# Eighteen of 32 wide up units as halves between expert blocks, four chains of blocks instead of five, the rows as the held matrix, and the slot list by one-hot products

## The chip, the cores and the metric

The kernel runs on all 8 cores of one Trainium2 chip. The cores do not talk to each other: each takes 1024 of the 8192 tokens (and a halo of 144 for attention) and holds its own copy of every weight. The metric is the device time in microseconds of the slowest core.

## The reference, cut to what matters

One layer: banded attention with a layer norm, then a mixture of experts with a layer norm. The part that matters here:

```python
x_lat = x @ fc1_w.T                                    # 1024 latent columns
h = relu2(einsum('tl,eil->eti', x_lat, w1))            # 32 experts, inner size 1024
h = h * cw.T[:, :, None]                               # weight of the token's 8 experts, else 0
y_lat = einsum('eti,eli->tl', h, w2)
routed = y_lat @ fc2_w.T
shared = relu2(x @ shared_up_w.T) @ shared_down_w.T    # inner size 4096
return shared + routed
```

relu2 is the square of the relu. Each token takes the best 8 experts out of two of four groups; the kernel computes only those.

## The kernel before, in words

**Stages of a core.** Attention (to 375 us), the output projection with the layer norm and the gate (to 549), `fc1` (to 612), then **the up stage**, **the expert stage**, and a tail: shared down product, sum over the 8 experts, `fc2`, layer norm.

**Up stage** (lines 524 to 537, 612 to 917 us). 32 wide units: `up(g)` multiplies one 128-column slice of `shared_up_w` (`ups`, four buffers, 1 MB of f32 read and cast on the way) with all 1024 tokens, as two halves of 16 matmuls of 128x512. ScalarE takes relu and square, SyncE writes the result to `d_inter`. Beside it VectorE works out the routing (`routing`): the rank of each token within its expert, and from it `widx` (for each block, the row of the weight table, or an index out of bounds where the block needs no new weights). The lists that say which token fills which slot of which block go through HBM: 64 scatters (`send`, line 1148) into `d_meta`, and one read back into `meta_i` (line 1270), from which VectorE makes `rowi` (line 1011).

**Blocks and chains.** A core's 8192 assignments are put into 95 blocks of 128 slots, sorted by expert; an expert has 2 or 3 blocks here, and some 14 to 17 blocks at the end are empty. `block_of(o)` deals them to five chains of 19 consecutive blocks: the o-th block computed is block `19*(o%5) + o//5`. A chain has one buffer for w1 and one for w2 (`w1h[c]`, `w2h[c]`). `load_w1(o+5)` is issued when block o is done with the buffer; where `widx` is out of bounds the DMA moves nothing. So a real load happens at the start of a chain and at each change of expert in it: 35 on core 2, 34 on core 0. A round below is one block of each chain.

**Order within a block** (TensorE, lines 539 to 584): `first(o)` (64 matmuls, w1 held, 128 columns of rows moving), `x_transp(o+1)` (8 transposes of gathered rows, from `xg`, which must have landed), `second(o-1)` (16 matmuls of 128x512). `xT`, `hT` and the accumulators of `second` are doubled, `ysb` threefold, `xg` sixfold.

**GpSimd** issues, all in one queue and in this order, for each block: two loads for w1 (`load_w1(o+5)`), the gather of rows (`rows(o+6)`), the scatter of the result (`y_send(o-1)`), and the load for w2 (`load_w2(o+4)`).

## Time and profile before

| | us |
|---|---|
| median of 3 runs (2286.22 to 2327.03) | 2303.64 |
| the profiled execution | 2289.03 |
| its span on the slowest core, core 2 | 2287.0 |
| spans of the cores | 2218.0 to 2287.0 |
| TensorE busy, core 2 | 1872.1 (82%) |

A page has one row per engine and 40 slices of the span; a group of instructions is told with its count, its busy time and the mean of one. On TensorE a mean is longer than the step from one matmul to the next, as they overlap; the step is read from a timeline.

### The profile page before, as it was taken

The numbers are of one execution on the slowest core, as the hardware profiler recorded it, in microseconds if no ns is written. First come the engines' busy times: TensorE is split into PE (matmuls) and PEld (weight loads), VectorE is DVE, ScalarE is ACT, GpSimd is POOL, SyncE is SP. The second block draws the span as 40 slices with busy tenths as digits, with TensorE's granted clock in tenths as the row PEclk, the third lists the DMA queues.
The fourth block names the chain that finished last, engine by engine and source line by source line (L and its number), as shares of the span: only waits on it lengthen the run. The fifth ranks groups of instructions, "written<-read, shape, count | busy, mean of one in ns | idle before, by whom it ended". The sixth has DMA issues, their size and how long they took to land.

```text
span 2287.0 us, 36734 instructions; the slowest of 8 cores (2218.0 to 2287.0 us)
## 1 busy us (share of the span) xinstructions
PE 1872.1 (82%) x13976; PEld 1074.3 (47%) x13976; DVE 762.9 (33%) x1283; ACT 481.4 (21%) x951; POOL 644.9 (28%) x717
## 2 busy tenths in 40 slices
PE   5998987999999766688787786888788778549978
PEld 2444443555444222566465463656466554224433
DVE  0466665443330000222222221223132221166548
ACT  0444443111232121212122121222122110000001
POOL 2011110000003740455454453545365340000000
PEclk9999997999999788899899898989899889869989
DMA  9687872446165899999869599995998999989953
GB/s 158 105 128 119 127 128 74 122 136 130 42 113 96 135 153 180 191 235 214 181 128 187 123 205 179 202 206 122 222 185 183 189 192 255 269 201 234 218 120 147
DMA packets 118121, 373.62 MB, mean 163 GB/s; under 512 B 43160, under 2 KB 45736, under 8 KB 104256
## 3 DMA queue, kind: packets, MB, share of 16 engines
q0 software_dynamic: 85744, 284.04, 66.6%
q1 hardware_dynamic: 32208, 87.24, 11.8%
q8 instruction: 117, 1.92, 0.4%
q14 instruction: 52, 0.43, 0.1%
HBM read 1005.13 MB, written 94.01 MB: 481 GB/s over the span
## 4 chain that ended last, share of the span: by engine, by line
PE 48%; DMA 29%; issue 7%; another core or an unknown queue 6%; DVE 6%; POOL 2%; ACT 1%; DVEq 0%; ACTq 0%; POOLq 0%; SPq 0%
PE P L556 9%; PE P L571 8%; DMA w2h<-w,widx 8%; PE P L533 8%; DMA w1h<-w1c,widx 7%; DMA ys<-y 6%; PE P L449 5%; PE P L356 4%; DMA ups<-up 3%; DVE ysum L1031 3%; PE P L489 2%; PE P L628 2%; DMA x0b<-xkv 2%; PE P L341 2%
## 5 line engine op out<-in xcount | busy, mean ns | idle before, releaser
L556 PE MATMUL P<-xT,w1h 128*128 128x128 bf16 x6080 | 386.1, 224 | 75.5 <-issue 40.5
L571 PE MATMUL P<-w2h,hT 128*128 128x512 bf16 x1520 | 386.9, 412 | 72.4 <-DMA w2h<-w,widx 67.1
L556 PEld LDWEIGHTS P<-xT,w1h 128*128 128x128 bf16 x6080 | 365.0, 101 | 113.1 <-issue 94.4
L533 PE MATMUL P<-x1b,ups 128*128 128x512 bf16 x1024 | 245.1, 398 | 58.2 <-DMA ups<-up 31.4
L597 PE MATMUL P<-dnp,interb 128*128 128x512 bf16 x1024 | 227.3, 385 | 66.3 <-DVE acc L1045 54.7
L571 PEld LDWEIGHTS P<-w2h,hT 128*128 128x128 bf16 x1520 | 154.0, 105 | 268.5 <-issue 135.7
L765 ACT ACTIVATE rt<-P 128x512 f32<-128x512 f32 x190 | 112.6, 597 | 767.8 <-PE P L556 442.5
L1065 DVE TENSOR_SCALAR ysb<-P,meta_i 128x1024 f32<-128x1024 f32 x95 | 121.9, 1283 | 451.8 <-DMA y<-ysb,meta_i 311.7
L1022 DVE TENSOR_TENSOR hT<-rt 128x512 bf16<-128x512 f32 x190 | 128.7, 690 | 300.2 <-ACT rt L765 292.7
L533 PEld LDWEIGHTS P<-x1b,ups 128*128 128x128 bf16 x1024 | 102.1, 101 | 200.6 <-issue 94.2
L1163 POOL DMA_INDIRECT y<-ysb,meta_i x95 | 102.4, 1078 | 327.8 <-DVE ysb L1065 312.1
L597 PEld LDWEIGHTS P<-dnp,interb 128*128 128x128 bf16 x1024 | 101.2, 99 | 192.5 <-issue 76.2
L1031 DVE TENSOR_REDUCE ysum<-ys 128x512 bf16<-128x4096 f32 x16 | 114.2, 7144 | 129.5 <-DMA ys<-y 129.5
L356 PE MATMUL P<-x0b,wqh 128*128 128x512 bf16 x512 | 145.7, 380 | 0.0
L1131 POOL DMA_INDIRECT w1h<-w1b,widx x95 | 97.7, 1029 | 135.3 <-PE P L556 67.6
L449 PE MATMUL P<-wo,ao 128*128 128x512 bf16 x512 | 115.8, 386 | 0.0
L1155 POOL DMA_INDIRECT xg<-xl,rowi x95 | 95.2, 1003 | 55.1 <-issue 28.6
L1142 POOL DMA_INDIRECT w2h<-w,widx x95 | 100.0, 1053 | 28.9 <-issue 28.0
L1135 POOL DMA_INDIRECT w1h<-w1c,widx x95 | 94.1, 990 | 31.1 <-issue 31.1
L543 PE MATMUL P<-ident,xg 128*128 128x128 bf16 x760 | 68.1, 224 | 41.9 <-issue 30.7
L757 ACT ACTIVATE xT<-P 128x1024 bf16<-128x1024 bf16 x95 | 96.9, 1020 | 16.9 <-PE P L543 10.6
L678 ACT ACTIVATE sc<-sc,col 128x272 f32<-128x272 f32 x128 | 66.8, 522 | 155.9 <-DVE col L955 155.9
(159 smaller groups left out, 1678.5 us busy)
## 6 DMA issues: line engine op xcount, KB each, us to landing
ys<-y SPq DMA_DIRECT2D x16, 2048.0 KB, 19.4
w1b<-w1a POOLq DMA_DIRECT2D x32, 512.0 KB, 12.7
ups<-up POOLq DMA_DIRECT2D x32, 512.0 KB
dnp<-dn POOLq DMA_DIRECT2D x32, 512.0 KB, 11.4
wqh<-wq POOLq DMA_DIRECT2D x16, 512.0 KB, 5.9
wo<-wo POOLq DMA_DIRECT2D x16, 512.0 KB, 8.2
xr<-xres SPq DMA_DIRECT2D x8, 1024.0 KB, 5.2
x<-xr SPq DMA_DIRECT2D x8, 1024.0 KB, 5.5
```

What stands on the lines that cost most here:

```text
L356: ins = t.matmul(bank(b), wqh[sl][:, fc * 128:(fc + 1) * 128], x0b[:, fc * TH + 128 + wi * 512:fc * TH + 640 + wi * 512], start=(fc == 0), ...
L449: ins = t.matmul(bank(b), ao[:, c * 1024 + tt * 128:c * 1024 + tt * 128 + 128], wo[:, c * 2048 + ch * 512:c * 2048 + ch * 512 + 512], star ...
L533: ins = t.matmul(bank(b), ups[g % 4][:, c * 128:(c + 1) * 128], x1b[:, c * 1024 + wi * 512:c * 1024 + wi * 512 + 512], start=(c == 0), sto ...
L556: ins = t.matmul(bank(b)[:, (mi % 4) * 128:(mi % 4) * 128 + 128], w1h[c][:, lc * 1024 + mi * 128:lc * 1024 + mi * 128 + 128], xT[o % 2][:, ...
L571: ins = t.matmul(pairof(b)[:, wi * 512:wi * 512 + 512], hT[o % 2][:, ic * 128:(ic + 1) * 128], w2h[c][:, ic * 1024 + wi * 512:ic * 1024 + ...
L597: ins = t.matmul(bank(dn_bank(tt)), interb[:, (8 * ig + i) * 1024 + tt * 128: (8 * ig + i) * 1024 + tt * 128 + 128], dnp[n % 4][:, (i % 4) ...
L765: s.activation(rt[hb][:, :], bank(b), AF.Relu).then_inc(done[b], 1)
L1022: v.tensor_mul(hT[o % 2][:, hb * 512:hb * 512 + 512], rt[hb][:, :], rt[hb][:, :]).then_inc(s_ht, 1)
L1031: v.reduce_sum(ysum[:, n * 512:n * 512 + 512], ys8[n % 2][:, :].rearrange("p (j c) -> p c j", j=8), axis=AX.X).then_inc(s_ysum, 1)
L1065: v.tensor_single_scalar(ysb[o % NYB][:, :], pairof(b)[:, :], meta_f[:, 2 * k + 1:2 * k + 2], ALU.mult).then_inc(done[b], 1)
L1142: g.indirect_dma_start(out=w2h[c][:, :], out_offset=None, in_=d_w2, in_offset=bass.IndirectOffsetOnAxis(ap=widx[:, k:k + 1], axis=0), boun ...
L1163: g.indirect_dma_start(out=d_y8, out_offset=bass.IndirectOffsetOnAxis(ap=meta_i[:, 2 * k:2 * k + 1], axis=0), in_=ysb[o % NYB][:, :], in_o ...
```

## The change: what it does

- **Up units** 0 to 13 stay ahead of the experts, 18 are moved behind: as 36 halves, one after `second(o-1)` in 36 of the first 90 blocks (`halves(o)`). `ups` has three buffers, not four, `ist` two, not four. GpSimd loads the matrix of unit g+3 in the block's turn, behind `load_w2`.
- **Chains**: four of 24 blocks (the last of 23); 95 blocks as before. Each load is now issued four blocks ahead.
- **Rows held**: `first` holds a 128x128 piece of `xT` and moves w1, 512 columns at a time: 16 matmuls for 64. The result has rows as partitions, so 8 transposes (`h_transp`) of `hq` and one copy by ScalarE to `hT` are added.
- **Buffers**: `xT`, `hT` single, one pair of banks for `second`, `ysb` two, `xg` three.
- **Slot list**: instead of scatters through HBM, 64 pairs of VectorE operations make one-hot matrices, and 64 matmuls of 128x475 sum them into one bank (`table`), spread over halves 12 to 27; `slotid`, `slotw` and `rowi` are made from it.
- The loads of expert matrices ahead of block 0 begin at unit 7, not 20. The loads for the tail begin at block 92, not 91 (`interb`), and behind block 91, not 90 (`dnp`).

GpSimd, the turn of one block. Before, in the fourth chain's turn (names: `w1h3` is chain 3's w1, `xg3` the fourth row buffer):

```order
L1131 DMA w1h3_120<-w1b,widx_51 128x2048
L1135 DMA w1h3_120<-w1c,widx_51 128x6144
L1155 DMA xg3_130<-xl,rowi_52 128x1024
L1163 DMA y8<-ysb2_141,meta_i_53 8192x1024
L1142 DMA w2h2_124<-w2,widx_51 128x8192
```

Of the change, a turn with an up unit in it, and the start of the next:

```order
L1205 DMA w1h0_133<-w1b,widx_51 128x2048
L1209 DMA w1h0_133<-w1c,widx_51 128x6144
L1223 DMA xg2_146<-xl,rowi_52 128x1024
L1231 DMA y8<-ysb1_148,slotid_53 8192x1024
L1216 DMA w2h3_140<-w2,widx_51 128x8192
L1240 DMA ups0_85<-up 128x2048
```

The order is the same; what moved is the distance: the gather of a turn was for the sixth block on and is now for the third.

TensorE, the blocks. Before:

```order
L556 MATMUL P0<-xT0_133,w1h4_121 128x128 x64
L543 MATMUL P1<-ident_43,xg5_132 128x128 x8
L571 MATMUL P3<-w2h3_125,hT1_136 128x512 x16
L556 MATMUL P0<-xT1_134,w1h0_117 128x128 x64
L543 MATMUL P1<-ident_43,xg0_127 128x128 x8
```

Of the change:

```order
L587 MATMUL P0<-w1h1_134,xT_141 128x512 x16
L575 MATMUL P1<-ident_43,xg0_144 128x128 x8
L611 MATMUL P2<-w2h0_137,hT_142 128x512 x16
L558 MATMUL P3<-x1b_84,ups0_85 128x512 x16
L599 MATMUL P1<-ident_43,hq_143 128x128 x8
L587 MATMUL P0<-w1h2_135,xT_141 128x512 x16
```

A block has gained 8 transposes and, in 36 of them, half an up unit; the transposes of the next rows still stand ahead of `second`.

GpSimd, the loads ahead of block 0 in the change (`ups` of units 12 to 15):

```order
L1240 DMA ups0_85<-up 128x2048
L1216 DMA w2h2_139<-w2,widx_51 128x8192
L1240 DMA ups1_86<-up 128x2048
L1240 DMA ups2_87<-up 128x2048
L1223 DMA xg0_144<-xl,rowi_52 128x1024
```

Three pairs of expert matrices now stand ahead of the matrix of unit 13 in the queue; before, they stood between units 20 and 31.

```diff
@@ -28,9 +28,10 @@
 NG = NH * NQT
 NUP = 32
 
-NCH = 5
-NS = 19
-NB = NCH * NS
+NCH = 4
+NS = 24
+NB = 95
+NDENSE = 14
 NBP = 96
 BIGW = 1 << 20
...
+
+
+def halves(o):
+
+    n = 2 * (NUP - NDENSE)
+    a, b = min(n, -(-o * n // 90)), min(n, -(-(o + 1) * n // 90))
+    return range(2 * NDENSE + a, 2 * NDENSE + b)
 
 
...
-    HB = [AX0 + 32768, CE, CE + 32768, AX0, CE + 65536]
+    r_lh = sb("r_lh", [128, 128], F32, RB + 25216)
+    r_v5 = sb("r_v5", [128, 5 * 64], F32, RB + 25728)
+    r_w = sb("r_w", [128, 192], F32, RB + 27008)
+    r_wb = sb("r_wb", [128, 64], BF16, RB + 27776)
+    r_tab = sb("r_tab", [128, 5 * NB], F32, RB + 27904)
+    assert 27904 + 20 * NB <= 32768
+    NTB = 8
+    one_p = [sb(f"one_p{i}", [128, 128], BF16, UB + 20480 + 256 * i)
+             for i in range(NTB)]
+    one_b = [sb(f"one_b{i}", [128, 5 * NB], BF16, VB + 960 * i)
+             for i in range(NTB)]
+
+    HB = [CE, CE + 32768, AX0, AX0 + 32768]
     w1h = [sb(f"w1h{c}", [128, 8192], BF16, HB[c]) for c in range(NCH)]
     w2h = [sb(f"w2h{c}", [128, 8192], BF16, HB[c] + 16384) for c in range(NCH)]
-    XR = AX0 + 65536
-    NXG = 6
-    xgoff = [XR + 32768 + 2048 * i for i in range(3)] + [XR + 2048 * i for i in range(3)]
-    xg = [sb(f"xg{i}", [128, 1024], BF16, xgoff[i]) for i in range(NXG)]
-    xT = [sb(f"xT{i}", [128, 1024], BF16, XR + 6144 + 2048 * i) for i in range(2)]
-    hT = [sb(f"hT{i}", [128, 1024], BF16, XR + 10240 + 2048 * i) for i in range(2)]
-    rt = [sb(f"rt{i}", [128, 512], F32, XR + 14336 + 2048 * i) for i in range(2)]
-    NYB = 3
-    ysb = [sb(f"ysb{i}", [128, 1024], F32, XR + 18432 + 4096 * i) for i in range(NYB)]
-    assert 18432 + 4096 * NYB <= 32768 and XR + 32768 + 6144 <= LIMIT
+    xT = sb("xT", [128, 1024], BF16, UB + 20480)
+    hT = sb("hT", [128, 1024], BF16, UB + 22528)
+    hq = sb("hq", [128, 1024], BF16, UB + 24576)
+    NXG = 3
+    xg = [sb(f"xg{i}", [128, 1024], BF16, UB + 26624 + 2048 * i) for i in range(NXG)]
+    NYB = 2
+    ysb = [sb(f"ysb{i}", [128, 1024], F32, VB + 4096 * i) for i in range(NYB)]
+    assert UB + 26624 + 2048 * NXG <= AX0 and VB + 4096 * NYB <= LIMIT
...
+        def table(n0, n1):
+            if n0 == 0:
+                take("4", ("tab",))
+            for n in range(n0, n1):
+                t.wait_ge(s_one, 2 * n + 2)
+                ins = t.matmul(bank("4")[:, 0:5 * NB], one_p[n % NTB][:, :],
+                               one_b[n % NTB][:, :], start=(n == 0), stop=(n == 63))
+                if n < 63:
+                    ins.then_inc(s_oneu, 1)
+                else:
+                    ins.then_inc(full["4"], 1)
+
+        def up_half(n):
+            g, wi = n // 2, n % 2
+            b = "0123"[n % 4] if g < NDENSE else "67"[wi]
+            if wi == 0:
+                t.wait_ge(s_up[g % 3], 16 * (g // 3 + 1))
+            take(b, ("up", g, wi))
+            for c in range(DC):
+                ins = t.matmul(bank(b), ups[g % 3][:, c * 128:(c + 1) * 128],
+                               x1b[:, c * 1024 + wi * 512:c * 1024 + wi * 512 + 512],
+                               start=(c == 0), stop=(c == DC - 1))
+            ins.then_inc(full[b], 1)
+
+        for n in range(2 * NDENSE):
+            if n == 2:
                 positions()
-            t.wait_ge(s_up[g % 4], 16 * (g // 4 + 1))
-            for wi in range(2):
-                b = "0123"[(2 * g + wi) % 4]
-                take(b, ("up", g, wi))
-                for c in range(DC):
-                    ins = t.matmul(bank(b), ups[g % 4][:, c * 128:(c + 1) * 128],
-                                   x1b[:, c * 1024 + wi * 512:c * 1024 + wi * 512 + 512],
-                                   start=(c == 0), stop=(c == DC - 1))
-                ins.then_inc(full[b], 1)
+            if n >= 12:
+                table(4 * (n - 12), 4 * (n - 12) + 4)
+            up_half(n)
...
             t.wait_ge(s_w1[c], 32 * (s + 1))
             evicted(("xT", o))
+            take("0", ("h", o, 0))
+            take("1", ("h", o, 1))
+            for lc in range(MC):
+                for hb in range(2):
+                    ins = t.matmul(bank("01"[hb]),
+                                   xT[:, lc * 128:(lc + 1) * 128],
+                                   w1h[c][:, lc * 1024 + hb * 512:lc * 1024 + hb * 512 + 512],
+                                   start=(lc == 0), stop=(lc == MC - 1))
+                    if lc == MC - 1:
+                        ins.then_inc(full["01"[hb]], 1)
+
+        def h_transp(o):
+            take("3", ("hT", o))
             for hb in range(2):
-                b = "01"[hb]
-                take(b, ("h", o, hb))
-                for mi in range(4 * hb, 4 * hb + 4):
-                    for lc in range(MC):
-                        ins = t.matmul(bank(b)[:, (mi % 4) * 128:(mi % 4) * 128 + 128],
-                                       w1h[c][:, lc * 1024 + mi * 128:lc * 1024 + mi * 128 + 128],
-                                       xT[o % 2][:, lc * 128:(lc + 1) * 128],
-                                       start=(lc == 0), stop=(lc == MC - 1))
-                ins.then_inc(full[b], 1)
+                t.wait_ge(s_hq, 2 * o + hb + 1)
+                for i in range(4 * hb, 4 * hb + 4):
+                    ins = t.transpose(bankh("3")[:, i * 128:(i + 1) * 128],
+                                      hq[:, i * 128:(i + 1) * 128], ident[:, :])
+            ins.then_inc(full["3"], 1)
...
             if o > 0:
                 second(o - 1)
+            for n in halves(o):
+                up_half(n)
+            h_transp(o)
...
+            for n in halves(o):
+                s.wait_ge(s_hq, 2 * o + n % 2 + 1)
+                if n > halves(o)[0] + 1:
+                    s.wait_ge(s_ib, n - 1)
+                up_out(n)
+            b = produced(s, ("hT", o))
+            s.activation(hT[:, :], bankh(b), AF.Copy).then_inc(done[b], 1)
...
+        for n in range(64):
+            if n >= NTB:
+                v.wait_ge(s_oneu, n - NTB + 1)
+            v.tensor_single_scalar(one_p[n % NTB][:, :], cst[:, C_IO:C_IO + 128],
+                                   r_lh[:, n:n + 1], ALU.is_equal).then_inc(s_one, 1)
+            v.scalar_tensor_tensor(
+                one_b[n % NTB][:, :].rearrange("p (c b) -> p c b", c=5),
+                kk[:, 0:NB].unsqueeze(1).to_broadcast([128, 5, NB]),
+                r_lh[:, 64 + n:65 + n],
+                r_v5[:, 5 * n:5 * n + 5].unsqueeze(2).to_broadcast([128, 5, NB]),
+                ALU.is_equal, ALU.mult).then_inc(s_one, 1)
+        b = produced(v, ("tab",))
...
+        for i in range(NXG):
             v.memset(xg[i][:, :], 0.0).then_inc(s_xgz, 1)
-        v.wait_ge(s_meta, 16)
-        v.tensor_single_scalar(rowi[:, 0:NB], meta_i[:, :].rearrange("p (k c) -> p c k", c=2)
-                               [:, 0], 3, ALU.arith_shift_right).then_inc(s_rowi, 1)
-        produced(v, ("up", NUP - 1, 1))
-        for i in range(3, NXG):
-            v.memset(xg[i][:, :], 0.0).then_inc(s_xgz, 1)
+        v.tensor_single_scalar(rowi[:, 0:NB], slotid[:, 0:NB], 3,
+                               ALU.arith_shift_right).then_inc(s_rowi, 1)
...
-        for u in range(NUP):
-            if u >= 4:
-                produced(g, ("up", u - 4, 1))
-            elif u == 0:
-                produced(g, ("wo", NQT - 1, 3))
-            g.dma_start(ups[u % 4][:, :], d_up[u]).then_inc(s_up[u % 4], 16)
-            if u == 18:
-                g.wait_ge(s_msrc, 1)
-                g.wait_ge(s_nometa, 16)
-            if 18 <= u < 26:
-                for x in range(8 * (u - 18), 8 * (u - 18) + 8):
-                    send(x)
-            if u == 20:
+        def load_up(u):
+            if u >= 3:
+                produced(g, ("up", u - 3, 1))
+            g.dma_start(ups[u % 3][:, :], d_up[u]).then_inc(s_up[u % 3], 16)
+
+        produced(g, ("wo", NQT - 1, 3))
+        for u in range(NDENSE + 3):
+            load_up(u)
+            if u == 7:
                 g.wait_ge(s_widx, 1)
-                g.wait_ge(s_pc, 16 * NPC)
+                produced(g, ("fc1", NQT - 1, 1))
+                load_w1(0)
+            if u == 8:
+                load_w2(0)
+            if u == 9:
                 load_w1(1)
-            if u == 22:
+            if u == 10:
                 load_w2(1)
-            if u == 24:
+            if u == 11:
                 load_w1(2)
-            if u == 26:
+            if u == 12:
                 load_w2(2)
-            if u == 28:
-                load_w1(0)
-            if u == 29:
-                load_w2(0)
-            if u == 30:
+            if u == 14:
+                g.wait_ge(s_rowi, 1)
+                for i in range(2):
+                    g.wait_ge(s_xlo[i], 16 * (NQT // 2))
+                g.wait_ge(s_xgz, NXG)
+                for o in range(NXG):
+                    rows(o)
                 load_w1(3)
-            if u == 31:
+            if u == 15:
                 load_w2(3)
-        g.wait_ge(s_rowi, 1)
-        for i in range(2):
-            g.wait_ge(s_xlo[i], 16 * (NQT // 2))
-        g.wait_ge(s_xgz, 3)
-        for o in range(3):
-            rows(o)
-        produced(g, ("up", NUP - 1, 1))
-        for i in range(4):
-            g.wait_ge(s_io[i], 16 * (NUP // 4))
-        load_w1(4)
-        load_w2(4)
-        g.wait_ge(s_xgz, NXG)
-        for o in range(3, NXG):
-            rows(o)
         for o in range(NB):
             produced(g, ("h", o, 1))
             if o + NCH < NB:
                 load_w1(o + NCH)
             if o + NXG < NB:
-                produced(g, ("xT", o))
                 rows(o + NXG)
             if o > 0:
                 y_send(o - 1)
                 if o - 1 + NCH < NB:
                     load_w2(o - 1 + NCH)
-            if o == NB - NCH:
+            if o == NB - 4:
...
-            o = NB - NCH + 1 + ig // 2
+            o = NB - 3 + ig // 2
```

## Rows read from the trace of the kernel before

**Rows 1.** Cores: span, clock.
```profile
core 0: 2226.4 us, clock 0.928
...
core 2: 2287.0 us, clock 0.919
```

**Rows 2.** Engines by stretch, core 2; each engine: busy us (instructions).
```profile
core 2: us, PE busy (x) PEld busy (x) DVE busy (x) ACT busy (x) POOL busy (x), PEclk, DMA share, GB/s
612.00:753.00 141.00, 136.52 (x628) 61.06 (x627) 29.07 (x54) 45.85 (x75) 32.76 (x41) 0.98 0.53 100
753.00:917.00 164.00, 108.95 (x413) 41.65 (x411) 1.12 (x2) 32.52 (x54) 61.08 (x66) 0.80 0.97 159
921.00:1909.00 988.00, 802.90 (x8352) 561.25 (x8352) 244.95 (x283) 200.94 (x285) 474.43 (x462) 0.91 0.90 185
1206.00:1280.00 74.00, 49.51 (x514) 34.67 (x511) 12.70 (x15) 12.44 (x18) 28.05 (x27) 0.86 1.01 181
```

**Rows 3.** Timeline, TensorE, one block back to back.
```profile
1573.83 3.74 PE L556 MATMUL P<-xT,w1h 128*128 128x128 bf16 x64
1577.41 0.61 PE L543 MATMUL P<-ident,xg 128*128 128x128 bf16 x8
1577.85 3.62 PE L571 MATMUL P<-w2h,hT 128*128 128x512 bf16 x16
1581.31 0.89 PE L556 MATMUL P<-xT,w1h 128*128 128x128 bf16 x13
```

**Rows 4.** Waits, 920 to 1910: us in total, times, longest.
```profile
DVE ysb L1065 <- DMA y<-ysb,meta_i: 299.3, 28, 23.2
...
PE P L571 <- DMA w2h<-w,widx: 67.1, 13, 9.2
...
PE P L556 <- issue: 40.5, 76, 1.4
PE P L543 <- issue: 30.7, 51, 1.3
...
PE P L556 <- DMA w1h<-w1c,widx: 24.9, 7, 5.5
...
PE P L543 <- DMA xg<-xl,rowi: 10.9, 2, 6.5
...
PE P L571 <- issue: 4.6, 8, 1.1
```

**Rows 5.** Chain of waits: start, us, what.
```profile
921.31 0.99 POOL w1h L1131
...
925.20 25.12 DMA xg<-xl,rowi
```

**Rows 6.** Chain of waits, 1336 to 1396.
```profile
1345.17 1.01 POOL y L1163
...
1346.48 48.12 DMA w2h<-w,widx
1394.60 0.45 issue
1395.06 1.36 PE P L571 x3
```

**Rows 7.** Timeline, GpSimd's issues of one block.
```profile
1341.28 0.99 POOL L1131 DMA_INDIRECT w1h<-w1b,widx  x1 [1.32 <-remote]
1342.57 0.99 POOL L1135 DMA_INDIRECT w1h<-w1c,widx  x1 [0.30 <-issue]
1343.86 1.00 POOL L1155 DMA_INDIRECT xg<-xl,rowi  x1 [0.30 <-issue]
1345.17 1.01 POOL L1163 DMA_INDIRECT y<-ysb,meta_i  x1 [0.30 <-issue]
1346.48 1.02 POOL L1142 DMA_INDIRECT w2h<-w,widx  x1 [0.31 <-issue]
```

**Rows 8.** Timeline, GpSimd, up units: each issue waits for a finished unit.
```profile
640.83 0.53 POOL L1174 DMA_DIRECT2D ups<-up  x1 [6.38 <-PE P L533]
647.74 0.53 POOL L1174 DMA_DIRECT2D ups<-up  x1 [6.38 <-PE P L533]
```

**Rows 9.** By tile w1h, core 0: min/median/max ns, first and last start.
```profile
L556 PE MATMUL P<-xT,w1h x6080: 216/219/314, 920.8 to 1843.3; 128*128 128x128 bf16 x197
```

**Rows 10.** By tile w2h, core 0.
```profile
L571 PE MATMUL P<-w2h,hT x1426: 376/379/634, 936.9 to 1850.0; 128*128 128x512 bf16 x179
```

**Rows 11.** By tile w2h, core 2.
```profile
L571 PE MATMUL P<-w2h,hT x1520: 376/379/634, 936.9 to 1908.7; 128*128 128x512 bf16 x190
```

**Rows 12.** Groups by line and shape, VectorE, 611 to 660: busy, mean ns.
```profile
L883 DVE TENSOR_TENSOR r_big<-cst,r_n 128x1024 f32<-128x1024 f32 x3 | 3.7, 1226 | 0.3
...
L1009 DVE MEMSET xg<- 128x1024 bf16 x3 | 2.7, 912 | 0.7 <-DVE msrc_i L926 0.3 <-issue 0.3
...
L899 DVE TENSOR_TENSOR r_val<-r_pos,r_n 128x256 f32<-128x256 f32 x1 | 0.4, 426 | 0.1
...
L893 DVE TENSOR_SCALAR r_n<-r_n,cst 128x96 f32<-128x96 f32 x1 | 0.3, 269 | 0.1
```

**Rows 13.** Timeline, SyncE, the tail.
```profile
1891.63 30.75 SPq L1280 DMA_DIRECT2D interb<-inter  x2
1922.63 7.12 SPq L1286 DMA_DIRECT2D acc<-x  x1
1929.95 101.36 SPq L1294 DMA_DIRECT2D ys<-y  x6
```

**Rows 14.** Groups by line, whole span: busy, mean ns, idle before.
```profile
L765 ACT ACTIVATE rt<-P 128x512 f32<-128x512 f32 x190 | 112.6, 597 | 767.8 <-PE P L556 442.5
L1065 DVE TENSOR_SCALAR ysb<-P,meta_i 128x1024 f32<-128x1024 f32 x95 | 121.9, 1283 | 451.8 <-DMA y<-ysb,meta_i 311.7
L1022 DVE TENSOR_TENSOR hT<-rt 128x512 bf16<-128x512 f32 x190 | 128.7, 690 | 300.2 <-ACT rt L765 292.7
...
L757 ACT ACTIVATE xT<-P 128x1024 bf16<-128x1024 bf16 x95 | 96.9, 1020 | 16.9 <-PE P L543 10.6
```

More of the change, by code:

```diff
@@ L195, in pairof @@
         return P[int(b[0]) // 2]
-    REGIONS = [str(i) for i in range(8)] + ["45", "67"]
+    REGIONS = [str(i) for i in range(8)] + ["45"]
     def sem(name):
@@ L217, in build_nc @@
     s_xlo = [sem("s_xlo0"), sem("s_xlo1")]
-    s_up = [sem(f"s_up{i}") for i in range(4)]
-    s_io = [sem(f"s_io{i}") for i in range(4)]
-    s_nometa = sem("s_nometa")
-    s_send = sem("s_send")
-    s_meta = sem("s_meta")
+    s_up = [sem(f"s_up{i}") for i in range(3)]
+    s_io = [sem("s_io0"), sem("s_io1")]
     s_pc = sem("s_pc")
@@ L256, in build_nc @@
     s_rl = sem("s_rl")
-    s_ht = sem("s_ht")
+    s_hq = sem("s_hq")
     s_ysum = sem("s_ysum")
@@ L763, in scalar_prog @@
                 if o > 0:
-                    s.wait_ge(s_ht, 2 * o + hb - 1)
+                    s.wait_ge(s_hq, 2 * o + hb - 1)
+                s.wait_ge(s_ib, halves(o).start)
                 s.activation(rt[hb][:, :], bank(b), AF.Relu).then_inc(done[b], 1)
@@ L907, in routing @@
         step(v.tensor_single_scalar(s2, s0, 7, ALU.arith_shift_right))
-        step(v.scalar_tensor_tensor(addr[:, :], s1, float(NB), s2, ALU.mult, ALU.add))
+        step(v.tensor_copy(r_lh[:, 0:64], s1))
+        step(v.tensor_copy(r_lh[:, 64:128], s2))
         def tke(ap):
@@ new lines, in routing @@
+        v5 = r_v5[:, :].rearrange("p (x c) -> p x c", c=5)
+        step(v.tensor_copy(v5[:, :, 0:2],
+                           cst[:, C_HILO:C_HILO + 128].rearrange("p (x c) -> p x c", c=2)))
+        for i in range(3):
+            w = r_w[:, 64 * i:64 * i + 64]
+            step(v.tensor_copy(r_wb[:, :], w))
+            step(v.tensor_copy(v5[:, :, 2 + i:3 + i], r_wb[:, :].unsqueeze(2)))
+            if i < 2:
+                step(v.tensor_tensor(r_w[:, 64 * i + 64:64 * i + 128].unsqueeze(2),
+                                     w.unsqueeze(2), v5[:, :, 2 + i:3 + i], ALU.subtract))
@@ new lines, in routing, with part @@
+        b = produced(v, ("tab",))
+        v.tensor_copy(r_tab[:, :], bank(b)[:, 0:5 * NB]).then_inc(done[b], 1)
+        read_out(v, ("tab",))
+        def part(i):
+            return r_tab[:, NB * i:NB * i + NB]
+        step(v.scalar_tensor_tensor(part(0), part(0), 64.0, part(1), ALU.mult, ALU.add))
+        step(v.tensor_single_scalar(part(1), part(1), 0.5, ALU.is_le))
+        step(v.scalar_tensor_tensor(part(0), part(1), float(NOTOKEN + 1), part(0),
+                                    ALU.mult, ALU.add))
@@ L930, in vector_prog @@
+        step(v.tensor_scalar(slotid[:, 0:NB], part(0), 1.0, None, ALU.subtract))
+        step(v.tensor_tensor(part(2), part(2), part(3), ALU.add))
+        step(v.tensor_tensor(slotw[:, 0:NB], part(2), part(4), ALU.add))
     def vector_prog(v):
         v.memset(col[:, 6:7], 1e-5).then_inc(s_const, 1)
-        v.memset(nometa[:, :], NOTOKEN).then_inc(s_const, 1)
         v.memset(pbf[0][:, 272:384], 0.0).then_inc(s_const, 1)
@@ L1223, in gpsimd_prog @@
                     load_w2(o - 1 + NCH)
-            if o == NB - NCH:
+                for n in halves(o - 1):
+                    if n % 2 == 1 and n // 2 + 3 < NUP:
+                        load_up(n // 2 + 3)
+            if o == NB - 4:
                 for n in range(4):
```

138 lines of the change are left out of this document (60 added, 78 removed).

## The prediction

> **What bounds the kernel now.** I read the cores first [rows 1]: core 2 is the slowest of eight, core 0 some 60 us faster. The busy times by stretch [rows 2] come next. The up stage runs dense on TensorE to 753 (136.5 busy of 141 us) with the DMA engines half used (0.53); from 753 to 917 DMA is full (0.97), TensorE has 109 of 164. The expert stage, 921 to 1909, has TensorE busy 802.9 of 988 us and DMA at 0.90. Neither is full: they take turns. The reader is to see why in the chain of waits. A gather of rows, 256 KB, lands 25.12 us after its issue [rows 5], because the loads for chain 4 were issued just ahead of it, from 921.31; a w2 load lands 48.12 us after its issue and TensorE starts with it [rows 6]. So GpSimd's queue is served in the order of its issues, and a small transfer pays for the large ones ahead. The waits [rows 4] say who feels it: the scatter of results (299.3 us of VectorE, up to 23.2) and TensorE for w2 and w1 (67.1 + 24.9).
>
> **Prices.** A pair of expert matrices puts 128 x 16384 bf16 = 4.19 MB into SBUF; a stretch full of them moves 181 GB/s [rows 2], so 23 us, and the 25.12 us agree. Of the expert stage's 0.90 x 988 = 889 us of DMA, the 31 pairs that core 2 loads in it take 713; the rest, less the tail's first loads, is 1.7 us a block. An up unit costs 0.53 x 141 = 75 us over 17 units = 4.4 us, its write to `inter` with it. TensorE's block takes 7.48 us back to back (1573.83 to 1581.31) [rows 3], in the mean 802.9 / 95 = 8.45, a factor of 1.13, mostly matmuls behind a wait, at 1.2 GHz (granted clock 0.91 [rows 2]; up to 634 ns against 379 in the median [rows 11]).
>
> **Part 1, the up stage.** 18 units of 6.91 us (the step of GpSimd's releases, 640.83 to 647.74 [rows 8]) leave the dense stage, which would then end at 612 + 3 + 14 x 6.9 = 712 plus 64 table matmuls at about 0.2 = 725. But the loads now set it. Unit 7's matrix is issued at 647.7 [rows 8], then three pairs stand before the matrix of unit 13. From 753 to 917 DMA was busy 159 us for 4 pairs and 12 units: a pair costs (159 - 53) / 4 = 26.5 there. Three pairs and seven units: 110.5 us, so unit 13's matrix lands at 759 and its halves end at 768. Before the last half come the last table matmuls; behind them copy, five small operations, three memsets of 0.91 [rows 12], `rowi`, three issues of 1.3 [rows 7] and a landing: **block 0 starts at 775**, before at 921 [rows 9]. This part gains 146 us. VectorE's table isn't seen: a pair of its operations (128 and 475 columns) costs between the rows at 96 to 256 columns (0.27 + 0.43 = 0.7 us) and that of 1024 (0.43 + 1.23 = 1.7), 1.0 by the slope; 64 pairs from 656 end between 701 and 765, taken as 720, under cover of the loads. The 64 scatters that go away cost DMA next to nothing and GpSimd 1.3 us each, but `rowi`'s wait for them was covered by up units.
>
> **Part 2, TensorE in the expert stage.** `first` has the same columns: 16 matmuls of 512 step at 3.45 us in `second` [rows 3], 64 of 128 at 3.58. Added: 8 transposes, 0.44, and 36 / 95 of a half, 1.3. 3.45 + 0.44 + 3.45 + 0.44 + 1.3 = 9.1, times 1.13 = **10.3 us a block**. TensorE's gaps before `issue` are 40.5 + 30.7 + 4.6 us over 88 matmuls a block [rows 4]; with some 54 they would be 46, a gain of up to 30 us, where TensorE is the bound. The Trainium skill (Runtime: NRT & Kernel Launch, Instruction fetch mechanics) says that each sequencer fetches ahead through its own queue and that this is mostly hidden; by that the gaps are not fetches and fewer instructions give nothing. The rows do show gaps. I leave them out of both kernels' sums, since the sum for before comes out high without them.
>
> **Part 3, the loads.** Where experts change follows from the reference's routing, which I counted from its inputs. Core 2: 35 loads before and after; core 0: 34 and 34. So four chains save no load. Before, rounds of five blocks; after, of four. A round costs the larger of TensorE and DMA. Before: 5 x 8.45 = 42.3 against 23n + 8.5 for n loads. Core 2's n behind the first round: 3,1,2,1,1,3,0,3,1,2,2,0,3,1,2,1,3,1. Five threes at 77.5, four twos at 54.5, nine at 42.3, and the first at 42.3: 1029 us; measured 986 (922 to 1908.7 [rows 11]). Core 0 has 2,1,3,1,1,2,1,3,1,1,3,0,2,2,1,2,2,1: 983; measured 929 (920.8 to 1850.0 [rows 9, 10]). The sum is 4 to 6% high, as loads run ahead over a round.
>
> After: TensorE 4 x 10.3 = 41.2; DMA 23n + 10 (four blocks of 1.7, and 0.8 a block for up units). Core 0: 1,1,3,1,2,2,2,1,2,0,3,0,0,3,0,0,3,0,0,3,0,2,1. The changes of the chains fall together: five threes at 79, five twos at 56, thirteen at 41.2, plus the first, less a missing block: 1241. Core 2: 3,0,4,0,3,1,1,1,2,1,2,1,0,2,1,0,2,1,1,2,0,3,0: one four at 102, three threes, five twos, fourteen at 41.2: 1227.
>
> How much of this runs ahead now? Before, a gather was for the sixth block on: five blocks, 40 us, of cover. After, `rows(o+3)` is issued behind `load_w1(o+4)` and is wanted behind `first(o+2)`: two blocks, 20 us, less 4 us of issues [rows 7]. The transposes stand ahead of `second` on TensorE, so everything waits. One pair (23) is more than the cover. `ysb` and the single pair of banks give three blocks; they are not first. So loads run ahead by half as much, and I take off 2.5%: core 0 1210, core 2 1196. Between nothing off and the full 5.8% lie 1169 to 1241.
>
> **Sum.** Core 0: 775 + 1210 = 1985. Its tail was 2226.4 - 1850.0 = 376 [rows 1, 10]. The reloads for it start a block later; SyncE issues `interb`, `acc` and `ys` one behind the other [rows 13], so 0 to 10 us, I take 5. Span 2366, and 2 around it (2289.03 against 2287.0): **2368 us**, 79 over the profiled 2289.03, which itself stands 0.6% below the median 2303.64. Cores change places: 0 becomes the slowest. Core 2: 775 + 1196 + 378 + 7 = 2356.
>
> **Rivals.**
> - *A. The gathers wait, as summed.* 0.55, 2310 to 2410.
> - *B. Work bounds, not depth.* If DMA were kept as busy as now, the expert stage would need (889 + 18 x 4.4) / 0.90 = 1076 us: 775 + 1076 + 376 + 7 = 2234; at 0.95, 2178. For it: the clusters of loads are followed by rounds with none, in which the queue could be emptied. Against it: the cover is 16 us, and it decides only if queue waits stay below that; the rows show 25 and 48. It ends on the other side. 0.12.
> - *C. The queue runs ahead as well as before.* The full 5.8% off, fewer gaps before `issue`: 2290 to 2325. For it: the single cores' sums differ from the measured by 20 us either way. 0.23.
> - *D. Worse.* Single `hT`, `xT` and banks add waits between engines each block, for which ScalarE's chain (two relus of 0.6, two copies of 1.0, some 3.7 us a block with the up halves) and VectorE's (two of 0.69, one of 1.28) leave room [rows 14], or the clock stays low behind more waits: 1 us a block gives 2460. 0.10.
>
> About 2% (46 us) is what a measurement of this kernel tells from no change. **Chances**: faster 0.11 (B, most of it), same 0.31 (C, the low edge of A), slower 0.58. The range takes in A and C and a little of D: 2285 to 2425.
>
> **What would show it.** TensorE's transposes (or ScalarE's `xT`) waiting for `xg<-xl,rowi` some 150 to 220 us in all, where now it is two waits, 10.9 us [rows 4]; the first expert matmul near 775; expert stage of core 0 near 1210, PE clock below 0.91; DMA share about 0.80 in it. If `first` waits for w1 and the gathers do not, the depth argument is wrong; if the up stage ends near 725, the loads were cheaper than 26.5; if the expert stage is under 1100, B was right.

## The result

The changed kernel takes 2326.2 us in the median of 8 runs, against 2291.73 us for 8 runs of the kernel before: a ratio of 1.0141, interval 1.0093 to 1.0190. It is slower, by some 32 us (1.4%), less than half of the 79 us forecast; by the 2% that the prediction sets it counts as the same, to which the prediction gave 0.31. (The ratio leaves out executions in which the cores of one die ran at a lower clock than the others.) The profiled execution took 2332.49 us, 43.5 more than that of before; on core 0 it is the longest of those that the ratio uses, with 2330.6 us where the others have 2312.8 to 2324.4.

The cores of the profiled execution, after: core, span, mean granted clock.

```profile
core 0: 2330.6 us, clock 0.916
...
core 2: 2284.7 us, clock 0.919
```

As forecast the two changed places [rows 1]: core 0 is 104 us longer, core 2 is 2 us shorter.

Work by tile after, on core 0 and then on core 2: the matmuls on w1 and on w2 (count, min/median/max ns, first to last start). They answer to [rows 9 to 11].

```profile
L587 PE MATMUL P<-w1h,xT x1474: 377/379/631, 776.3 to 1960.1; 128*128 128x512 bf16 x185
...
L611 PE MATMUL P<-w2h,hT x1478: 376/379/634, 790.1 to 1980.2; 128*128 128x512 bf16 x185
```

```profile
L611 PE MATMUL P<-w2h,hT x1520: 376/379/634, 792.4 to 1920.4; 128*128 128x512 bf16 x190
```

On core 0 the experts start at 776.3 (before 920.8: 145 us earlier) and end at 1980.2: a stage of 1204 us against 929. The tail is 2330.6 - 1980.2 = 350.4 against 376.4. So -145 + 275 - 26 = +104. On core 2, whose first expert matmul is at 778.5, the stage is 1142.

Engines by stretch after, core 0, then core 2, columns as in [rows 2]:

```profile
775.00:1980.00 1205.00, 926.13 (x5027) 456.36 (x5128) 244.18 (x284) 332.25 (x452) 491.12 (x483) 0.89 0.81 166
```

```profile
775.00:1980.00 1205.00, 979.86 (x5384) 479.81 (x5385) 246.26 (x285) 332.33 (x452) 500.01 (x491) 0.90 0.88 185
1206.00:1280.00 74.00, 58.84 (x342) 28.94 (x339) 16.90 (x20) 23.09 (x33) 36.21 (x36) 0.94 0.98 201
```

The last row is a stretch of core 2 full of transfers, as in [rows 2]; it moved 201 GB/s, where the one before moved 181.

TensorE's waits after, core 0, 776 to 1981: us in total, times, longest.

```profile
PE P L575 <- DMA xg<-xl,rowi: 222.0, 30, 17.9
PE P L575 <- issue: 24.7, 7, 8.0
PE P L611 <- DVE ysb L1145: 12.3, 3, 10.9
PE P L611 <- ACT hT L819: 6.8, 4, 2.0
PE P L599 <- issue: 5.3, 8, 1.4
PE P L611 <- issue: 1.5, 7, 0.2
PE P L587 <- ACT xT L801: 1.5, 1, 1.5
```

The waits for w1 and w2 of [rows 4] are gone; one new wait, for the gathered rows, has 222 of the 279 us in which TensorE is idle. The single `xT` and `hT` cost 8 us. The chain of waits shows what a gather is behind (start, us, what):

```profile
1031.47 1.28 POOL w1h L1205
...
1036.98 1.03 POOL w2h L1216
...
1040.86 0.99 POOL w1h L1205
1042.15 1.04 POOL w1h L1209
1043.50 40.44 DMA xg<-xl,rowi
1084.18 1.01 PE P L575 x8
```

Issues for w1, w2 and w1 again stand ahead of the gather, and its 256 KB take 40.44 us to land. The engines by stretch say how much moved meanwhile:

```profile
1041.00:1084.00 43.00, 18.48 (x93) 8.67 (x92) 6.45 (x8) 7.63 (x11) 13.75 (x13) 0.77 1.02 188
```

At 188 GB/s the 43 us are 8.1 MB, about two pairs of expert matrices (an estimate: which of the issues were in bounds no row shows).

### The profile page after: what moved, and what is told of

Its sections match the earlier page's. It is cut to its first block, busy times and chain, and to the rows that moved or that the text cites. A ratio compares the mean times of both kernels' runs of the same rounds, so it can differ in the third digit from the quotient of the medians.

```text
span 2330.6 us, 29657 instructions; the slowest of 8 cores (2242.0 to 2330.6 us)
## 1 busy us (share of the span) xinstructions
PE 1863.2 (80%) x10044; PEld 918.8 (39%) x10240; DVE 815.0 (35%) x1423; ACT 569.0 (24%) x1046; POOL 587.8 (25%) x652
## 4 chain that ended last, share of the span: by engine, by line
PE 44%; DMA 32%; DVE 7%; issue 7%; another core or an unknown queue 5%; POOL 3%; ACT 2%; DVEq 0%; ACTq 0%; POOLq 0%; SPq 0%
DMA xg<-xl,rowi 22%; PE P L611 9%; PE P L587 6%; PE P L463 5%; PE P L558 4%; PE P L640 3%; PE P L370 3%; DMA ups<-up 3%; PE P L671 2%; PE P L503 2%; DMA x0b<-xkv 2%; DVE ysum L1111 1%; PE P L355 1%; DMA dnp<-dn 1%
## 5 line engine op out<-in xcount | busy, mean ns | idle before, releaser
L587 PE MATMUL P<-w1h,xT 128*128 128x512 bf16 x1474 | 341.2, 381 | 3.9 <-ACT xT L801 1.5
L1145 DVE TENSOR_SCALAR ysb<-P,slotw 128x1024 f32<-128x1024 f32 x95 | 122.0, 1284 | 533.1 <-PE P L611 432.2
L1102 DVE TENSOR_TENSOR hq<-rt 128x512 bf16<-128x512 f32 x190 | 123.9, 692 | 434.3 <-ACT rt L810 377.4
L1231 POOL DMA_INDIRECT y<-ysb,slotid x95 | 96.3, 1013 | 485.5 <-DVE ysb L1145 462.7
L587 PEld LDWEIGHTS P<-w1h,xT 128*128 128x128 bf16 x1520 | 145.1, 98 | 161.0 <-issue 5.2
L575 PEld LDWEIGHTS P<-ident,xg 128*128 128x128 bf16 x760 | 54.6, 107 | 286.2 <-issue 273.7
L801 ACT ACTIVATE xT<-P 128x1024 bf16<-128x1024 bf16 x95 | 97.7, 1029 | 244.4 <-PE P L575 223.7
L819 ACT ACTIVATE hT<-P 128x1024 bf16<-128x1024 bf16 x95 | 96.7, 1018 | 231.5 <-PE P L599 148.0
L810 ACT ACTIVATE rt<-P 128x512 f32<-128x512 f32 x190 | 103.5, 595 | 176.2 <-PE P L587 101.6
L1205 POOL DMA_INDIRECT w1h<-w1b,widx x95 | 107.5, 1132 | 145.9 <-PE P L587 93.4
L370 PE MATMUL P<-x0b,wqh 128*128 128x512 bf16 x482 | 138.7, 379 | 1.5
L787 ACT ACTIVATE rt<-P 128x512 f32<-128x512 f32 x64 | 38.2, 597 | 318.5 <-PE P L558 275.5
```

The source lines that it names most:

```text
L370: ins = t.matmul(bank(b), wqh[sl][:, fc * 128:(fc + 1) * 128], x0b[:, fc * TH + 128 + wi * 512:fc * TH + 640 + wi * 512], start=(fc == 0), ...
L575: ins = t.transpose(bankh(b)[:, lc * 128:(lc + 1) * 128], xg[o % NXG][:, lc * 128:(lc + 1) * 128], ident[:, :])
L587: ins = t.matmul(bank("01"[hb]), xT[:, lc * 128:(lc + 1) * 128], w1h[c][:, lc * 1024 + hb * 512:lc * 1024 + hb * 512 + 512], start=(lc == ...
L810: s.activation(rt[hb][:, :], bank(b), AF.Relu).then_inc(done[b], 1)
L1102: v.tensor_mul(hq[:, hb * 512:hb * 512 + 512], rt[hb][:, :], rt[hb][:, :]).then_inc(s_hq, 1)
L1145: v.tensor_single_scalar(ysb[o % NYB][:, :], pairof(b)[:, :], slotw[:, k:k + 1], ALU.mult).then_inc(done[b], 1)
```

## The experiments

Stage lengths below go from the first to the last start on the two expert tiles. Runs on other chips differ, whatever the kernel: `a_tail` below leaves the blocks as they are, and its stage on core 0 is 1165 where the run above has 1204 (mean of the eight cores 1114 against 1141). So stages are compared with both, and 20 us on one core prove nothing. The kernel before was run beside all of them, on the same chip: median 2285.3 us beside `b_xg3`, `a_rows1st` and the two runs without loads, 2264.2 beside `a_xg5`, `a_second1st`, `a_rot23` and `a_dense32`, 2257.3 beside the last four. Each ratio is to that kernel.

**1. Depth of the gathers, in the kernel before.**

```
-    NXG = 6
+    NXG = 3
```

> The kernel before with three row buffers instead of six, nothing else. Gather theory: a gather is now wanted two blocks after its issue (about 16 us, less 4 us of issues, against 40 us), so the queue may no longer run ahead: on core 2 TensorE's transposes wait for the gathers 150 to 250 us (10.9 before) and the waits for w1 and w2 all but vanish; the expert stage of core 2 goes from 987 to 1030 or more (up to 1100), core 0's from 929 to 980 or more. The kernel is 40 to 100 us slower. Rival (TensorE's longer block makes the changed kernel's expert stage long, not the depth): the stage stays at 987, the time within 10 us.

Measured: 2380.94 us in the median and 2358.74 in the profiled execution, ratio 1.0358 (1.0243 to 1.0473), within the 40 to 100 us expected. The stage grew from 929 to 1004 on core 0, from 987 to 1072 on core 2, from 952 to 1044 in the mean. TensorE's waits on core 0, `b_xg3`:

```profile
PE P L543 <- DMA xg<-xl,rowi: 231.2, 39, 18.4
...
PE P L543 <- issue: 0.2, 1, 0.2
```

The three buffers alone turn the waits for w1 and w2 into one for the rows, of the size seen after the change, with five chains and everything else as before. That is the mechanism of the forecast by itself.

**2. Depth given back, in the changed kernel.** Five row buffers, two for up matrices; with that, the loads of expert matrices ahead of block 0 begin at unit 6, not 7.

```
-    ups = [sb(f"ups{i}", [128, 2048], BF16, UB + 4096 * i) for i in range(3)]
+    ups = [sb(f"ups{i}", [128, 2048], BF16, UB + 4096 * i) for i in range(2)]
-    NXG = 3
+    NXG = 5
```

> The changed kernel with five row buffers (two in the room of the third buffer of ups, which has two). Depth theory: the waits for gathers fall from 222 us to under 60 on core 0, but w1 and w2 (three blocks ahead) and ysb (two buffers) take over with 80 to 140; expert stage of core 0 1145 to 1180; start of block 0 up to 8 us later; the kernel 15 to 50 us faster than the changed one. Rival: the DMA engines' total work bounds: waits move from xg to w1 and w2, the stage stays within 10 us of 1204.

Measured: 2266.27 us, ratio 1.0021 (0.9992 to 1.0049): level with the kernel before. The stage of core 0 is 1127, below the 1145 to 1180 expected; the mean is 1076 (38 below `a_tail`, 65 below the first run, 48 below `a_rot23` on the same chip). The waits of TensorE, then of VectorE, core 0, `a_xg5`:

```profile
PE P L612 <- DVE ysb L1146: 191.2, 29, 13.9
...
PE P L576 <- DMA xg<-xl,rowi: 9.8, 1, 9.8
```

```profile
DVE ysb L1146 <- DMA y<-ysb,slotid: 446.3, 38, 24.4
```

One wait for the rows is left, at the start. The rival (work bounds, the stage stays within 10 us of 1204) falls. The next bound is not the loads of w1 and w2, as half expected, but `ysb`: TensorE waits 191 us for VectorE, which waits 446 us to write `ysb`, of which two buffers are left, until their scatter has gone through the same queue.

**3. No loads.** In both kernels experts are loaded at the chains' starts only; the loads at later changes of expert are left out.

```
-        step(v.tensor_tensor(chg, chg, cs, ALU.max))
+        step(v.tensor_tensor(chg, cs, cs, ALU.max))
```

> The changed kernel, expert matrices loaded at chain starts alone (blocks behind a change of expert are computed with the wrong expert's matrices; their output is wrong). What is left of the expert stage is TensorE's own: 9.1 us back to back, so 865 to 920 us on every core against 1204 on core 0: the loads cost core 0 some 300 us. Rival: if TensorE's block bounds, 1100 or more stays. Tail, first theory (its loads start earlier against the end of the last block, as blocks are slow and the queue is short): at most 350 us on all cores. Second theory (core 0 found HBM free since it was alone last): all cores end together here, so the tail is back at 376 or more.

> The kernel before, expert matrices loaded at chain starts alone (output wrong likewise). TensorE's own: 7.5 us back to back, 715 to 790 us against 929 and 987. The loads cost 150 to 250 us here, less than in the changed kernel although there are as many. Tail, first theory: blocks are as fast as before but the queue is short: 355 to 370. Second theory: 376 or more.

Measured: 2046.04 and 2177.43 us, one execution each. In the second, cores 4 to 7 had stages of 818 to 891 us without waiting for transfers (on cores 4 and 5 the gaps before `issue`, told of at the end, are 86 and 100 us), so it is read on the other four. Stages: 891 to 895 on all cores after, 725 to 728 before; 894 and 726 on core 0. Engines by stretch on core 0, `a_noload` and then `b_noload`:

```profile
775.00:1666.00 891.00, 869.89 (x5120) 439.08 (x5119) 244.58 (x284) 326.81 (x451) 491.90 (x480) 0.98 0.32 83
```

```profile
921.00:1647.00 726.00, 713.88 (x8335) 530.70 (x8332) 253.50 (x285) 199.68 (x284) 470.42 (x461) 0.99 0.30 85
```

Timeline of TensorE in `a_noload`, a block with a half and the start of the next (start, us):

```profile
1200.56 3.62 PE L587 MATMUL P<-w1h,xT 128*128 128x512 bf16 x16
1204.01 0.61 PE L575 MATMUL P<-ident,xg 128*128 128x128 bf16 x8
1204.46 3.62 PE L611 MATMUL P<-w2h,hT 128*128 128x512 bf16 x16
1207.91 3.62 PE L558 MATMUL P<-x1b,ups 128*128 128x512 bf16 x16
1211.37 0.61 PE L599 MATMUL P<-ident,hq 128*128 128x128 bf16 x8
1211.81 3.62 PE L587 MATMUL P<-w1h,xT 128*128 128x512 bf16 x16
```

TensorE's own stage is 168 us longer after the change: 36 halves of 3.46 are 125, 95 times 8 transposes at 0.44 are 42, and `first` at 3.45 for 3.58 gives back 12; 9 are idle time (21 against 12), and the last few are not accounted for. The 145 us gained ahead of the experts are thus paid in full. What the loads add on core 0 is 1204 - 894 = 310 after and 929 - 726 = 203 before. After, by the stretches, 56 are matmuls that take longer (926 busy against 870, at a granted clock of 0.89 against 0.98) and some 258 are idle time (279 against 21), most of it for the rows (222).

Both expectations also named the tail: at most 350 us (or 355 to 370) if its start alone counts, 376 or more if the other cores' work does. It took 357 to 377 us after (mean 367) and 359 to 384 on the four cores before (mean 371): neither. Experiment 8 comes back to this.

**4. The rows ahead of w1 in GpSimd's turn**, changed kernel.

```
-            if o + NCH < NB:
-                load_w1(o + NCH)
             if o + NXG < NB:
                 rows(o + NXG)
+            if o + NCH < NB:
+                load_w1(o + NCH)
```

> The changed kernel with each turn's gather issued ahead of its w1 load. Gather theory: the gather no longer waits for the 10 us load of its own turn, the cover grows from 16 to about 27 us: the transposes wait 100 to 160 us on core 0 (222), some of it comes back at w1 and w2; expert stage of core 0 1150 to 1190 (1204), the kernel 15 to 50 us faster than the changed one. Rival (TensorE's block, or the DMA engines' work as such, bounds): no change, within 5 us.

Measured: 2313.12 us, ratio 1.0160 (1.0074 to 1.0247); stages 1190 on core 0, 1122 in the mean; the rows were waited for 265 us. A miss: the wait did not shrink, and "no change", the rival's forecast, came closer (the ratio of the changed kernel is 1.0141). The order inside a turn moves a gather past one load, but the loads of the turns before still stand ahead of it; that this is the reason is argued, not shown. It does not save the rival, which experiment 2 rules out.

**5. The next block's transposes behind `second`**, changed kernel: TensorE then has `second` to do while the gather lands.

```
-            if o + 1 < NB:
-                x_transp(o + 1)
...
+            if o + 1 < NB:
+                x_transp(o + 1)
```

> The changed kernel with x_transp(o+1) behind second(o-1) on TensorE. Gather theory: each of some 30 waits shortens by the 3.45 us of second, up to 100 us, while in blocks without an up half the copy of xT lies bare, 0.7 us in some 60 blocks, 40 us, and is hidden only where TensorE waits anyway: expert stage of core 0 1140 to 1190. Rival (the queue's work bounds, waits only move): stage 1204 or up to 40 longer.

Measured: 2299.08 us, ratio 1.0157 (1.0100 to 1.0213); stages 1155 on core 0, 1121 in the mean. The stage of core 0 is in the range expected, but hardly below the 1165 of `a_tail`, and the ratio is no better than the changed kernel's. The waits moved rather than went. TensorE's, core 0, `a_second1st`:

```profile
PE P L575 <- DMA xg<-xl,rowi: 177.3, 29, 18.4
PE P L587 <- ACT xT L801: 60.1, 54, 1.4
```

With the transposes right ahead of `first`, each of 54 blocks waits about 1.1 us for ScalarE's copy.

**6. Other starts of the chains**, so that their changes of expert fall less together: block 24c + 23 (mod 95) is the first of chain c (the table that marks the starts is moved with it).

```
-    return NS * (o % NCH) + o // NCH, o % NCH, o // NCH
+    return (NS * (o % NCH) + o // NCH + ROT) % NB, o % NCH, o // NCH
```

> The changed kernel with the four chains cut at other places: chain c starts at block 24c + 23 (modulo 95). Same loads but for one, same order, same buffers; what changes is which rounds the changes of expert fall into. Cluster theory: the sum of rounds (larger of 41.2 and 23n + 10) goes on core 0 from 1241 to 1173, on cores 1, 2, 4, 5, 7 by -8, -53, -53, 0, 0; so core 0's expert stage falls by some 70 us, core 2's and 4's by some 50, core 5's and 7's stay. (Cores 3 and 6, where the counted loads before were off by one or two, may rise by 20 to 60.) Core 0 is then not the slowest. Rival (core 0 is slow for another reason, its place on the chip or the number of its loads): all cores move by less than 15 us and core 0 stays last.

Measured: 2297.67 us, ratio 1.0155 (1.0083 to 1.0226); stages 1172 on core 0, 1150 on core 2, 1124 in the mean. By the sum over rounds core 0 should have lost about 70 us and core 2 about 53. Core 0's is 32 shorter than in the first run and 7 longer than in `a_tail`, core 2's is longer than in either (1142 and 1123). A miss, and it concerns the forecast: the counts of loads in a round do not tell one core's stage to 50 us.

**7. All 32 units ahead**, changed kernel (no halves between blocks; loads ahead of block 0 begin at unit 20 again).

```
-NDENSE = 14
+NDENSE = 32
```

> The changed kernel with all 32 up units ahead of the experts, the expert loads beside units 20 to 31 as before; four chains, rows held and the list by one-hot products stay. From the sums: block 0 starts at 900 to 920 (775), the expert stage of core 0 has 9.0 us a block and no up matrices, 1100 (1070 to 1130) against 1204, so its end is 2000 to 2030 against 1980: the kernel is 15 to 50 us slower than the changed one. Rival (the halves between blocks cost more than they hide): the end is before 1980 and the kernel is faster.

Measured: 2359.21 us, ratio 1.0427 (1.0362 to 1.0492); first expert matmul at 903 to 910, stage 1089 on core 0, and the rows waited for 263 us. `a_rot23` and `a_second1st`, timed on the same chip with 14 units ahead, take about 2298: moving the units is by itself a gain of some 60 us, a little more than the 15 to 50 expected. The loss lies in the rest of the change.

**8. When the tail's loads start.** The step that failed (below) is the tail. `interb` and the first down matrices are issued at a fixed block before the end; here one block later, in either kernel (`b_tail`: 92 for 91, `a_tail`: 93 for 92). The edit in the changed kernel:

```
-            if o == NB - 4:
+            if o == NB - 3:
...
-            o = NB - 3 + ig // 2
+            o = NB - 2 + ig // 2
```

> The kernel before with the tail's first loads (down projection's matrices and `interb`) issued one block later in the order of the program; nothing else changed. It asks why the tail behind the expert stage was shorter after the change (core 0: 350.5 us against 376.4). Theory 1 (the tail's loads start a fixed number of blocks ahead of the end of the expert stage, and a block takes longer after the change, so they are further along when it ends): `interb` moves from 27 us ahead of the last `second` to about 19, the first sum of the tail on core 0 from 81 us behind it to about 89, tail of core 0 about 384, and the other cores' up to 8 us longer too. Theory 2 (the loads compete with other cores', and the tail's length is set by how many cores are in it together, not by its own start): tails as before within 3 us in the mean of the cores, 376 on core 0.

> The same one-block delay of the tail's first loads, in the changed kernel. Theory 1: `interb` from 35 to about 24 us ahead of the last `second` on core 0, first sum from 63 us behind it to about 74, tail of core 0 from 350.5 to about 361, mean of the eight tails (368) up by about 8 to 11. Theory 2: no change in the mean beyond 3 us.

Measured, in the profiled executions: 2258.56 us (beside 2257.3 for the kernel before) and 2299.54. Sums of the 8 experts' rows on core 0 (count, min/median/max ns, first to last start), in the kernel before, after the change, in `b_tail` and in `a_tail`:

```profile
L1031 DVE TENSOR_REDUCE ysum<-ys x16: 7034/7176/7202, 1930.7 to 2122.5; 128x512 bf16<-128x4096 f32 x16
```

```profile
L1111 DVE TENSOR_REDUCE ysum<-ys x16: 7027/7182/7221, 2043.1 to 2227.8; 128x512 bf16<-128x4096 f32 x16
```

```profile
L1031 DVE TENSOR_REDUCE ysum<-ys x16: 7031/7183/7211, 1897.8 to 2089.7; 128x512 bf16<-128x4096 f32 x16
```

```profile
L1111 DVE TENSOR_REDUCE ysum<-ys x16: 7031/7182/7207, 2015.2 to 2196.2; 128x512 bf16<-128x4096 f32 x16
```

Counted from the last `second` (1850.0, 1980.2, 1811.4 and 1937.0):

| core 0 | `interb` issued | first sum | tail | mean of 8: first sum | mean of 8: tail |
|---|---|---|---|---|---|
| before | -27 | +81 | 376 | 82 | 372 |
| `b_tail` | -21 | +86 | 381 | 87 | 378 |
| after | -35 | +63 | 350 | 66 | 368 |
| `a_tail` | -16 | +78 | 361 | 86 | 369 |
| `b_xg3` | -40 | +49 | 357 | 57 | 353 |
| `a_noload` | -34 | +79 | 365 | 77 | 367 |

Within each kernel theory 1 holds: with the later start the first sum came 6 and 15 us later on core 0 and its tail grew by 5 and 11, about as expected. In the mean of the cores the tail grew by 6 in the kernel before but only by 1.3 in the changed one. That mean is disturbed: cores 6 and 7 of the first run have tails of 392 and 394 with an early first sum, and the stretches of the tail show why. Core 5, then core 7, after the change:

```profile
2100.00:2200.00 100.00, 99.16 (x460) 44.70 (x459) 64.51 (x24) 0.00 (x0) 7.39 (x14) 1.00 0.96 230
2100.00:2200.00 100.00, 100.00 (x383) 41.41 (x382) 45.13 (x16) 0.00 (x0) 5.80 (x11) 0.81 0.83 182
```

TensorE is busy on both, but core 7 was granted a clock of 0.81 and got through 383 matmuls, core 5 at 1.00 through 460; core 6 was at 0.81 too. What lowered it is not shown. Over cores 0 to 5 alone the tails go from 370 to 378 in the kernel before and from 360 to 369 in the changed one, about theory 1's 8 us and 8 to 11 us. (Each is a single execution, and those of a pair are on different chips.)

The start does not set the tail alone. `a_noload` issues `interb` as early as the changed kernel, and its first sum still comes at +79. Between issue and first sum the DMA engines are busy all the time, 98 us on core 0 after, 108 before, 114 in `a_noload`. There all cores end within 12 us of each other, and behind the last `second` core 0's engines moved 261 GB/s; after the change core 0 ends 58 us behind the mean of the others, and they moved 302. That is what theory 2 would have, but core 0 before, 27 us ahead of the others, moved 298: its share stays open.

**9. All remedies together**: five row buffers with 4 and 5; and the same with 6.

> The changed kernel with five row buffers (two for up matrices), the rows' gather issued ahead of the load of the next first matrix, and the transposes of the next block behind `second` instead of ahead of it. With five buffers alone the gathers no longer waited and the expert stage of core 0 took 1127 us; the other two edits shorten a wait that is then nearly gone. Theory 1 (with five buffers the gather's depth is no bound any more; now the scatter of results and the loads themselves are): stage of core 0 within 20 us of 1127, ratio to the kernel before 0.99 to 1.01. Rival (the order in the queue and on TensorE still costs, hidden in the waits for `ysb`): stage of core 0 at 1060 to 1100, ratio 0.97 to 0.985.

> The same with the chains started 23 blocks on (24c + 23 mod 95), which spreads the rounds in which several chains change their expert. With three row buffers it took 32 us from core 0's stage and moved the others by -65 to +8. With five, loads can run ahead, so clusters should matter less: theory 1 says core 0 10 to 20 us below the run without the shift and the ratio 0.985 to 1.0; the rival, that clusters are worth as much whatever the depth, says 30 us or more, ratio below 0.985.

Measured: 2287.31 us, ratio 1.0130 (1.0087 to 1.0173), stages 1136 on core 0, 1106 in the mean; and 2290.07 us, ratio 1.0128 (1.0071 to 1.0184), 1156 and 1092. In the first the stage of core 0 is within 20 us of 1127, as theory 1 has it, but the ratio is above its range; in the second the stage is 19 us longer, not 10 to 20 shorter. Both rivals missed too. Together the remedies are worse than the five buffers alone. TensorE's waits, core 0, `a_combo`:

```profile
PE P L612 <- DVE ysb L1146: 142.4, 24, 15.0
PE P L588 <- ACT xT L802: 67.8, 58, 1.5
```

The copy of `xT` costs 68 us for a gather that no longer has to be waited for, and the wait for `ysb` gives back only 49 of them (191 to 142); whether rows ahead of w1 did harm too was not separated. No version tried beats the kernel before.

## Why the prediction was off

**The step that failed is the tail.** The sum has 376 + 5 for core 0; it measured 350.4, 31 us less, and those are most of the 36 us between 2368 and 2332.5. The forecast took the 376 us of [rows 1, 10] as a constant of the program and asked only what a start one block later costs [rows 13]. It put that at +5, and the term moved by -26. The same stretch belonged on the scale of blocks: the loads start three or four blocks ahead of the end, and these blocks had been forecast to take 12.7 us (1210 / 95) instead of 9.8 (929 / 95). One block later and each of them slower, `interb` went out 35 us ahead instead of 27, so the expert stage hid more of the tail, and not less. Of the 26 us, 18 lie ahead of the first sum (+81 to +63), 7 between the first and the last (192 to 185), 1 behind. Experiment 8 moved the start alone and moved the first sum and the tail with it, in both kernels, by at most 1 us for each us of start: the 8 us of earlier start explain up to 8 of the 26. What made the rest is open; `a_noload`, with the same start, has a tail of 365. It is no accident of one execution: the tail of core 0 is 350 and 348 in `a_rows1st` and `a_rot23` as well.

The other executions of the changed kernel that the ratio uses took 6 to 18 us less on core 0 than the one read here. No trace shows in which term.

**The start of the experts**: 775 forecast, 776.3 measured. The last matrix was forecast to land at 759 and its half starts at 756.9; behind the last table matmul stand the copy, the small operations and three memsets, as summed. VectorE's table stayed under cover: it waited for TensorE, and TensorE for it 2.8 us in all.

**The mechanism**: three row buffers behind loads in one queue. The wait was forecast at 150 to 220 us and measured 222 to 229 on core 0, 175 to 214 on the others; experiment 1 adds it by the number of row buffers alone, and experiment 2 removes it by giving two back. Rival B (work bounds) fell: the DMA share on core 0 is 0.81 and not 0.90 or more; core 2 comes near it with 0.88, but its stage is 1142 and not 1076, and it waits 214 us for rows. Rival C (the queue runs ahead as before) would have no such wait.

**The stage**: 1210 forecast for core 0, 1204 measured; that is closer than the method deserves. Core 2 was forecast at 1196 and took 1142, 54 less, experiment 6 missed by as much, and the same blocks on another chip took 1165 on core 0. Two terms were off in opposite directions. A block of TensorE was put at 10.3; it measured 926 / 95 = 9.75, and 9.16 without loads, where 9.1 had been summed: the columns were right, the factor 1.13 should have been 1.07. With 9.75 for 10.3 the sum over core 0's rounds gives 1211 us before anything is taken off, 0.6% over the measured 1204; by the sum the 2.5% taken off for loads that run ahead should have been 0.6%. No run separates that term.

**The clock and the shares**: 0.89 (forecast: below 0.91) and 0.81 (0.80), as said.

**The gaps before `issue`** shrank on core 0 from 97.7 us (55.5 + 30.8 + 11.4) to 31.5. The reason weighed, that there are fewer instructions, is not needed for it: with the same instructions they differ as much from core to core; see below.

## What to carry to other kernels

Count how many issues ahead each small transfer of a shared queue is made, and compare that time with the largest load that can stand before it: giving up half the buffers for one stream can return a gain made elsewhere, and the next shortest stream (here the scatter) is then the bound. Work moved out of one stage is added in full to the next where the engine that does it is the same; here 145 us of start were bought with 168 us of TensorE, 125 of them the moved halves. A tail measured behind a stage is not a constant: what is loaded for it starts a number of steps ahead, so a slower stage can shorten its tail, here by up to 8 of the 26 us.
